# Attention and expert layer: Gelu with its bias from PSUM, bias columns copied ahead, 17 batches summed beside the last tiles

### Which function is being tuned?

```python
x = x + xattn(layernorm(x), ctx, ctx, ...)      # 16 heads, 77 keys
x = x + ffn(layernorm(x), ...)

def ffn(x, Wp, sim_matrix, temperature, W1, b1, W2, b2):
    ...
    top_v, top_i = jax.lax.top_k(gate_scores, 2)
    gate_probs = jax.nn.softmax(top_v, axis=-1)
    comb = jnp.sum(jax.nn.one_hot(top_i, E) * gate_probs[..., None], axis=-2)
    h = jax.nn.gelu(jnp.einsum('bsd,edf->ebsf', x, W1) + b1[:, None, None, :], approximate=False)
    eo = jnp.einsum('ebsf,efd->ebsd', h, W2) + b2[:, None, None, :]
    return jnp.einsum('ebsd,bse->bsd', eo, comb)
```

### Which lines change?

- Gelu is no longer one 128x512 pass over `h` in SBUF. Four 128x128 passes read the W1 product from PSUM and add b1 as a per-partition bias operand. `h` and the 128x512 addition on VectorE are gone; VectorE instead copies the 4 bias columns of tile j+2 into `b1c` (two buffers).
- `hT` has four buffers instead of two. TensorE's W1 product waits for Gelu of tile j-1 where it waited for `h`.
- ScalarE still copies the weight block of tile j+2 first and then does Gelu of tile j, both behind the W1 product of tile j.
- VectorE sums 17 batches beside the last 11 tiles (two or one a tile) instead of 11, and batches 17 to 23 right behind the last tile. GpSimd and ScalarE take part only in the sums of the last 8 batches.
- The outputs of the first four groups of batches are stored before the last results are loaded; the last loads are spread over two queues by k instead of by group; ScalarE's queue stores the last group.
- The pacing memsets of the last three tiles are dropped, and the last give-back doesn't wait for pacing.
- The combined table of both bias offsets (`bias_at`, `tab_b`) is gone; the offsets are worked out from `tab_w`. Other hunks, left out here, only adapt declarations and semaphore counts to that.

```diff
--- before
+++ after
@@ -62,12 +61,12 @@
     PTT = 64
-    EARLY = 11
-    LATER = 3
+    SUMMED = (2, 2, 1, 2, 1, 2, 1, 2, 1, 2, 1)
+    SUMS_FROM = N_TILES - len(SUMMED)
     POOL_OF_8 = (2, 5, 7)
-    assert NB % 4 == 0 and PART % 4 == 0 and max(PART_TILES) + AHEAD <= PTT
+    assert NB % 4 == 0 and PART % 4 == 0 and max(PART_TILES) <= PTT
     assert HG * SK <= 512 and HG == 4
-    TT = N_TILES + AHEAD
+    TT = N_TILES
     assert (NE - 1) * FC < 32
@@ -204,8 +201,8 @@
         xtT = sb("xtT", [P, 2, P])
-        h = sb("h", [P, 2, F])
-        hT = sb("hT", [P, 2, F])
+        b1c = sb("b1c", [P, 2, FC])
+        hT = sb("hT", [P, 4, F])
         eo = sb("eo", [P, FRING, D])
@@ -214,7 +211,7 @@
-            return b >= EARLY and b % 8 in POOL_OF_8
+            return b >= PART and b % 8 in POOL_OF_8
@@ -273,6 +270,11 @@
             for k in range(TOPK):
+                eng.dma_start(ys[:, c, k, :, :], res[c, k]).then_inc(y_loaded[c], 16)
+        def late_results(eng, k):
+            all_returned(eng, N_TILES)
+            for c in range(PART // CH, NB // CH):
                 eng.dma_start(ys[:, c, k, :, :], res[c, k]).then_inc(y_loaded[c], 16)
@@ -404,10 +406,10 @@
                     load_results(sp, j - late)
-            all_returned(sp, N_TILES)
-            load_results(sp, PART // CH)
-            for c in range(LATER, NB // CH):
+            for c in range(sum(SUMMED) // CH):
+                store(sp, c)
+            late_results(sp, 0)
+            for c in range(sum(SUMMED) // CH, NB // CH - 1):
                 store(sp, c)
@@ -562,12 +564,14 @@
                 after_tile(pool, FE["eo_ready"], j)
-                after_tile(pool, FE["paced"], j - 2)
+                if not known(j) or j < N_TILES - 1:
+                    after_tile(pool, FE["paced"], j - 2)
                 settled(pool)
...
                                              ).then_inc(returned[r], 16)
-                nc.gpsimd.memset(pace[:, m % 2, :], 0.0).then_inc(FE["paced"], 1)
+                if not known(j) or j < N_TILES - 3:
+                    nc.gpsimd.memset(pace[:, m % 2, :], 0.0).then_inc(FE["paced"], 1)
@@ -581,10 +585,9 @@
             steps(pool, give_back, 0, N_TILES - 1, LOOPED, N_TILES - 2, FRING, between)
-            pool.nop(nofuse=True).then_inc(all_given, 1)
-            for c in range(NB // CH):
+            for c in range(PART // CH, NB // CH):
                 mine = [b for b in range(c * CH, (c + 1) * CH) if on_pool(b)]
@@ -907,7 +910,7 @@
                     after_tile(pe, FE["w1c_ready"], j + 1)
-                    after_tile(pe, FE["h_ready"], j - 1)
+                    after_tile(pe, FE["act_ready"], j - 1)
                     for c in range(FC):
@@ -920,7 +923,7 @@
                     for c in range(FC):
-                        last = nc.tensor.matmul(ps_s[:, 2 + r, 0:D], hT[:, r, c * P:(c + 1) * P], w2s[:, bass.ds(e + c * D, D)],
+                        last = nc.tensor.matmul(ps_s[:, 2 + r, 0:D], hT[:, (m - 1) % 4, c * P:(c + 1) * P], w2s[:, bass.ds(e + c * D, D)],
                                                 start=(c == 0), stop=(c == FC - 1))
@@ -1143,9 +1146,13 @@
                 if has(j, 0, N_TILES):
-                    after_tile(act, FE["h_ready"], j)
-                    after_tile(act, FE["down_done"], j - 2)
-                    nc.scalar.activation(hT[:, r, :], h[:, r, :], ACT.Gelu).then_inc(FE["act_ready"], 1)
+                    after_tile(act, FE["up_done"], j)
+                    after_tile(act, FE["b1c_ready"], j)
+                    after_tile(act, FE["down_done"], j - 4)
+                    for c in range(FC):
+                        last = nc.scalar.activation(hT[:, m % 4, c * P:(c + 1) * P], ps_s[:, r, c * P:(c + 1) * P], ACT.Gelu,
+                                                    bias=b1c[:, r, c:c + 1])
+                    last.then_inc(FE["act_ready"], 1)
@@ -1169,17 +1176,11 @@
-            act.wait_ge(p_step, 3)
-            for c in range(PART // CH):
-                weigh(c)
-            all_returned(act, N_TILES)
-            for c in range(PART // CH + 1, NB // CH):
-                load_results(act, c)
-            for c in range(LATER):
-                store(act, c)
+            late_results(act, 1)
             act.wait_ge(p_step, 6)
...
                 weigh(c)
+            store(act, NB // CH - 1)
@@ -1604,14 +1597,24 @@
+            def sum_batches(a, z):
+                if a == 0:
+                    for stage in range(3):
+                        chances(0, stage)
+                    dve.wait_ge(p_step, 3)
+                for b in range(a, z):
+                    if b % CH == 0:
+                        after_y(dve, b // CH)
+                    first_sum(b)
+                for b in range(a, z):
+                    second_sum(b)
             def tile(j, m):
-                t = j - 1 + AHEAD
-                if has(j, -1, N_TILES) or has(t, 0, N_TILES):
-                    both = dve.value_load(tab_b[0:1, t:t + 1] if known(t) else tab_b[0:1, bass.ds(t, 1)],
-                                          min_val=0, max_val=33 * (NE - 1) * FC)
-                    e1, e2 = both % 32, both // 32 * (D // FC)
                 if has(j, -1, N_TILES):
-                    q = (m - 1) % FRING
+                    q, t = (m - 1) % FRING, j - 1
+                    e = dve.value_load(tab_w[0:1, t:t + 1] if known(t) else tab_w[0:1, bass.ds(t, 1)],
+                                       min_val=0, max_val=(NE - 1) * F)
+                    e2 = e // FC
                     after_dma(dve, returned, j - 1 - FRING, q)
@@ -1621,30 +1624,20 @@
                     nc.vector.tensor_copy(xtT[:, r, :], ps_u[r][:, 0:P]).then_inc(FE["xtT_ready"], 1)
-                if known(j) and N_TILES - EARLY <= j < N_TILES:
-                    b = j - (N_TILES - EARLY)
-                    if b == 0:
-                        dve.wait_ge(p_step, 3)
-                    if b % CH == 0:
-                        after_y(dve, b // CH)
-                    first_sum(b)
-                    if b > 0:
-                        second_sum(b - 1)
                 if has(j, 2, N_TILES):
-                    r = m % 2
+                    r, n = m % 2, j + 2
+                    e = dve.value_load(tab_w[0:1, n:n + 1] if known(n) else tab_w[0:1, bass.ds(n, 1)],
+                                       min_val=0, max_val=(NE - 1) * F)
                     after_tile(dve, FE["act_ready"], j)
-                    after_tile(dve, FE["up_done"], j + 2)
-                    nc.vector.tensor_tensor(h[:, r, :].rearrange("p (c t) -> p c t", c=FC),
-                                            ps_s[:, r, :].rearrange("p (c t) -> p c t", c=FC),
-                                            b1T[:, bass.ds(e1, FC)].unsqueeze(2).to_broadcast([P, FC, P]), ALU.add
-                                            ).then_inc(FE["h_ready"], 1)
+                    settled(dve)
+                    nc.vector.tensor_copy(b1c[:, r, :], b1T[:, bass.ds(e // P, FC)]).then_inc(FE["b1c_ready"], 1)
+                if known(j) and SUMS_FROM <= j < N_TILES:
+                    sum_batches(sum(SUMMED[:j - SUMS_FROM]), sum(SUMMED[:j - SUMS_FROM + 1]))
...
                     second_norm(NP - 1, NP - 1)
-                elif 0 <= j < 3:
-                    chances(0, j)
                 elif j == 3:
@@ -1665,17 +1658,17 @@
                 elif j == LOOPED:
-                    dve.wait_ge(tab_ready, 5)
-            steps(dve, tile, -3, N_TILES, LOOPED, N_TILES - EARLY - 1, FRING, between)
+                    dve.wait_ge(tab_ready, 2)
+            steps(dve, tile, -3, N_TILES, LOOPED, SUMS_FROM - 1, FRING, between)
+            sum_batches(sum(SUMMED), PART)
             for stage in range(3):
                 chances(1, stage)
-            dve.wait_ge(all_given, 1)
-            second_sum(EARLY - 1)
-            for c in range(EARLY // CH, NB // CH):
-                mine = [b for b in range(c * CH, (c + 1) * CH) if b >= EARLY and not on_pool(b)]
+            dve.wait_ge(p_step, 6)
+            for c in range(PART // CH, NB // CH):
+                mine = [b for b in range(c * CH, (c + 1) * CH) if not on_pool(b)]
                 after_y(dve, c)
```

More of the change, by code:

```diff
@@ L56, in xattn_moe_kernel @@
     N_ZEROS = 3
-    AHEAD = 3
     AFTER = 3
@@ L195, in xattn_moe_kernel @@
         tab_w = sb("tab_w", [1, TT], i32)
-        bias_at = sb("bias_at", [1, TT])
-        tab_b = sb("tab_b", [1, TT], i32)
         tab_r = sb("tab_r", [1, TT], i32)
@@ L250, in xattn_moe_kernel @@
         E = {n: sem(n) for n in names}
-        cnt_done, cnt_copied, tab_step, cols_ready, rows_ready, again_ready, again_T, skip_ready, tab_ready, p_step, bias_step = (
+        cnt_done, cnt_copied, tab_step, cols_ready, rows_ready, again_ready, again_T, skip_ready, tab_ready, p_step = (
             sem(n) for n in ("cnt_done", "cnt_copied", "tab_step", "cols_ready", "rows_ready", "again_ready", "again_T", "skip_ready",
```

(20 more changed lines are left out.)

### What did one profiled run look like?

The page is one execution under the profiler, slowest core; times in us unless marked ns, Lnnn a source line. Parts: engine busy times, 40 slices in busy tenths (PEclk is TensorE's granted clock), DMA queues, the critical chain, the costliest instruction groups (busy, mean ns, idle before and its releaser), DMA issues.

```text
span 388.9 us, 14132 instructions
## 1 busy us (share of the span) xinstructions
PE 346.3 (89%) x3564; PEld 294.4 (76%) x3565; DVE 304.3 (78%) x972; ACT 291.9 (75%) x846; POOL 277.2 (71%) x493
## 2 busy tenths in 40 slices
PE   4899999999999999999987689999999999999700
PEld 3476777777777768777765579999999999999700
DVE  6468999999999999999999746676666666668773
ACT  3589999999999999999988446666566666666611
POOL 5513467787777777777753657789999888798872
PEclk9999999999999999999999959999999999999965
DMA  3120233123330311120000131222222222249155
GB/s 90 43 62 21 76 92 99 50 77 99 96 93 25 96 42 42 50 70 28 22 23 24 51 71 42 72 65 78 79 77 79 74 69 69 68 141 289 34 150 173
DMA packets 42570, 29.19 MB, mean 75 GB/s; under 512 B 5443, under 2 KB 39311, under 8 KB 42528
## 3 DMA queue, kind: packets, MB, share of 16 engines
q1 hardware_dynamic: 34848, 18.60, 17.7%
q0 software_dynamic: 4320, 8.53, 6.6%
q10 hardware_dynamic: 3360, 1.57, 1.4%
HBM read 17.53 MB, written 11.62 MB: 75 GB/s over the span
## 4 chain that ended last, share of the span: by engine, by line
PE 61%; DVE 20%; issue 8%; DMA 3%; ACT 3%; DVEq 2%; POOL 1%; ACTq 0%; POOLq 0%; SPq 0%
PE ps_s L912 17%; PE ps_s L923 15%; PE ps_t L635 7%; PE ps_o L646 4%; PE ps_s L619 4%; DVE sums L1217 3%; PE ps_s L609 3%; DVE mx L1200 2%; DVE rows L1285 2%; PE ps_t L905 2%; PE ps_x L666 1%; DMA ys<-results 1%; PE ps_o L716 1%; PE ps_o L660 1%; PE ps_x L705 1%
## 5 line engine op out<-in xcount | busy, mean ns | idle before, releaser
L567 POOL DMA_INDIRECT results<-eo,didx x71 | 70.9, 999 | 21.4 <-POOL didx L556 9.6
L452 POOL DMA_INDIRECT lists<-rows,slots x64 | 66.9, 1045 | 18.0 <-issue 16.5
L912 PE MATMUL ps_s<-xtT,w1c 128*128 128x128 f32 x568 | 78.2, 282 | 0.9 <-DVE xtT L1623 0.9
L923 PE MATMUL ps_s<-w2s,hT 128*128 x568 | 75.5, 276 | 0.3 <-ACT hT L1148 0.3
L963 ACT ACTIVATE pT<-ps_t 77x512 f32<-77x512 f32 x128 | 73.9, 594 | 2.5 <-PE ps_t L635 2.5
L635 PE MATMUL ps_t<-identf,pr 128*77 128x128 f32 x512 | 74.3, 279 | 0.4 <-ACT pT L963 0.3
L912 PEld LDWEIGHTS ps_s<-xtT,w1c 128*128 128x128 f32 x568 | 71.5, 198 | 1.9 <-DVE xtT L1623 1.8
L1144 ACT ACTIVATE w1c<-w1s 128x512 f32 x71 | 44.8, 631 | 35.1 <-PE ps_s L912 34.0
L923 PEld LDWEIGHTS ps_s<-w2s,hT 128*128 128x128 f32 x568 | 69.5, 193 | 0.5 <-issue 0.5
L1637 DVE TENSOR_TENSOR h<-ps_s,b1T 128x512 f32<-128x512 f32 x71 | 49.1, 691 | 25.4 <-PE ps_s L912 23.5
L635 PEld LDWEIGHTS ps_t<-identf,pr 128*77 128x77 f32 x512 | 60.3, 150 | 6.4 <-issue 4.7
(11 more groups left out here) (211 smaller groups left out, 616.7 us busy)
## 6 DMA issues: line engine op xcount, KB each, us to landing
xt<-lists SPq DMA_DIRECT2D x71, 66.0 KB
ys<-results SPq DMA_DIRECT2D x14, 256.0 KB, 4.2
xin<-in_x_dram SPq DMA_DIRECT2D x16, 128.0 KB
w1s<-in_L_ffn_W_dram SPq DMA_DIRECT2D x8, 256.0 KB, 3.2
w2s<-in_L_ffn_W_dram SPq DMA_DIRECT2D x8, 256.0 KB, 3.5
out_dram<-x SPq DMA_DIRECT2D x5, 256.0 KB, 6.6
cin<-in_ctx_dram SPq DMA_DIRECT2D x16, 77.0 KB
results<-eo,didx POOLq DMA_INDIRECT x71
```

The lines of the kernel that those rows point to most:

```text
L452: nc.gpsimd.indirect_dma_start(lists, bass.IndirectOffsetOnAxis(ap=slots[:, r, s * TOPK + k:s * TOPK + k + 1], axis=0), rows[:, r, s, k, : ...
L567: nc.gpsimd.indirect_dma_start(results, bass.IndirectOffsetOnAxis(ap=didx[:, r:r + 1], axis=0), eo[:, r, :], None, bounds_check=TOPK * NTO ...
L912: last = nc.tensor.matmul(ps_s[:, r, c * P:(c + 1) * P], w1c[:, r, c * P:(c + 1) * P], xtT[:, r, :], start=True, stop=True)
L923: last = nc.tensor.matmul(ps_s[:, 2 + r, 0:D], hT[:, r, c * P:(c + 1) * P], w2s[:, bass.ds(e + c * D, D)], start=(c == 0), stop=(c == FC - 1))
```

### What were the times without the change?

| what | value |
| --- | --- |
| median of 3 runs | 389.55 us (387.22 to 389.56) |
| the profiled execution | 390.72 us |
| its span in the profile | 388.9 us, mean granted TensorE clock 0.966 |
| TensorE busy | 346.3 us (89%) |
| VectorE busy | 304.3 us (78%) |
| ScalarE busy | 291.9 us (75%) |
| GpSimd busy | 277.2 us (71%) |
| start of the last give-back | 370.54 us |

### What was expected?

The prediction took TensorE, at 1.88 us a tile, to bound the expert stage, with ScalarE just keeping up and the gain at the end. Sum: 389.5 - 1.2 - 0.5 - 0.3 + 0.5 = 388.0 us, between 384 and 395.

### Did it help?

New time over old: 1.037, so slower.

The kernel after takes 404.08 us (median of 10 runs, 402.07 to 404.36), the kernel before in the same session 389.53 us (10 runs). The ratio is 1.037, with a 95% interval of 1.034 to 1.041: the change makes the kernel slower by 14.5 us. The span of the profiled execution grew from 388.9 to 402.9 us.

What follows compares the result with a forecast made beforehand.

Steps and rivals of the forecast that it cites:

- The step that failed: Expert stage, VectorE: dropping the 128x512 bias add gains nothing on the path, as TensorE sets the pace and VectorE idles.
- The term for ScalarE (0 to 1 us): Expert tiles: one copy and four Gelus take 1.89 us against TensorE's 1.88, so ScalarE just keeps up, costing 0 to 1 us.
- The form: ScalarE's weighing of a batch, 386 ns each and 0.29 us start to start, taken as nearest to the four 128x128 Gelus.
- The other side, a ScalarE cycle over TensorE's: Expert tiles: Gelus not overlapping, 0.1 to 0.3 us more a tile, 395 us at 0.12; slower by over 1% 0.30.
- The last give-back, 1.2 us earlier: Kernel's end: without the last pacing memsets and with Gelu straight behind the matmuls, it starts about 1.2 us before 370.54 us.
- The loads of the last results, 0.5 us: Kernel's end, last give-back to first sum (8.1 us): early batches stored before, so loads share less, saving an estimated 0.5 us.
- the work behind them, 0.3 us: Kernel's end, behind the first sum on the last results: nearly the same, perhaps 0.3 us shorter.

### Why was the prediction wrong?

I predicted 388.0 us, between 384 and 395; it is 404.08 us. The main cause is a second register load a tile on VectorE, which the change adds where it replaces the combined table of offsets by two reads of `tab_w`. With both offsets read by one load again, and all else of the change kept, the kernel takes 389.64 us; with nothing but a second load added to the kernel before, it takes 400.62 us (2 runs) against 390.80.

- **The step that failed: "taking the 128x512 bias add off VectorE removes nothing from the path there; VectorE had idle time".** That the add itself was off the path is right. But I judged what VectorE could take by its busy time, and never put a price on the instruction the diff adds to it. In the trace after, VectorE's chain from one `eo` to the next is 1.96 us, of which 0.59 us between `xtT` and `b1c` and 0.66 us between `b1c` and `eo` go to the two loads: each is a record of 0.30 us, partly beside the arithmetic ahead, with 0.19 us of register arithmetic and shorter records behind it. In three tiles of eight the cycle is 2.2 to 2.55 us. The mean is 2.11 us a tile against TensorE's 1.90. Over tiles 24 to 56 that is 6.9 us. The Trainium skill says under "Perfetto Trace Analysis", section "Identifying the Most-Contended Engine", that for VectorE one should use the share of time busy to find the bottleneck; here the measurement differs and decides, as VectorE sets the pace while busy for 10.20 of 30 us.
- **The term for ScalarE (0 to 1 us) was nearly right.** I took 1.26 us for the four Gelus; they take 1.13 to 1.14 us, with 0.26 us from start to start. ScalarE's cycle is 1.89 us and it still waits 0.23 us of it for TensorE when VectorE is not in the way, so its own work is 1.66 us where I had 1.89. With one load tiles 24 to 56 take 60.7 us, as before, so the four Gelus cost nothing there. The form was the right neighbour: the Trainium skill, "ScalarE: Activation LUTs", section "What ACT_TABLE_LOAD costs", gives about 280 ns + 0.833 ns a column with a pointer bias, an estimate of 387 ns for 128 columns; the trace after has 369 ns, 18 ns less, and the measurement decides.
- **The other side, a ScalarE cycle over TensorE's, was the wrong rival.** With one 128x512 Gelu in place of the four the kernel takes 401.48 us and its tiles are no faster. I gave 395 us as the price of a slow ScalarE; the slow engine is VectorE.
- **The sums beside the last tiles had no term.** Two batches are four passes of about 0.26 us from start to start, 1.05 us a tile, on an engine that I had called idle. The second half of the change alone (the sums and the new end), on the kernel before, gives 395.63 us, 1.6% slower than without it: VectorE's cycle there is 2.54 us for two batches. With `h` gone and one load, the last 14 tiles cost 2.8 us more than before, 0.8 us of it in the one tile where the gate weights are now also worked out (2.84 against 2.03 us); with two loads they cost 8.1 us more.
- **The last give-back, 1.2 us earlier: the mechanism is there, the gain is not.** From the last `eo` to the last give-back are 1.11 us instead of 2.48, so 1.4 us gained. But the last two `eo` now come 1.72 and 1.82 us after the one ahead, where they came 0.97 and 1.05 us apart, as sums stand between them: 1.5 us lost. The change with one load shows what is left: its last give-back is at 370.02 us, 0.5 us earlier than before.
- **The loads of the last results, 0.5 us, and the work behind them, 0.3 us.** From the last give-back to the first sum the gain is 1.7 us; from there to the end 1.4 us are lost again: ScalarE waits for the last four batches' results until 2.2 us after the first sum (391.25 to 393.43 us), where before all six of its passes ran in one go from 0.06 us after the first sum, and GpSimd's last sum behind it ends 5.2 us after the first sum and not 3.8. Together 0.3 us (18.36 to 18.08 us) where I had 0.8. With one load the two are 1.3 us gained and 0.7 us lost.

So the whole of the change without the second load comes to no difference (0.999, 0.995 to 1.003), near the 388.0 us I had summed; the second load, which I left out, is worth 14.4 us. That nearness is in part luck: neither the 2.8 us of the last tiles nor the 1.8 us that tiles 0 to 24 gain with one load (47.1 against 48.9 us) were in my sum. What stays open is how much of a load's cost is the load and how much the register arithmetic behind it, as every run changes both together, and why the three tiles behind the loop's branch take longer than the other five.

### What carries over to other kernels?

Price every instruction that a diff adds to an engine, the ones that aren't counted as busy too: a register load is not free because its engine is idle two thirds of the time. Add up the engine's whole cycle of a tile from one start to the next, gaps included, and compare that with the pace of the stage; an engine whose queue heads the chain of waits is the limit, whatever its busy share. Where two offsets come from one table, one packed load and some arithmetic on registers can be worth more than all the rest of a change.

### What did the runs show of the hardware that I had not expected?

- A register load costs VectorE's sequencer time and not its arithmetic. Its record is 0.30 us (median of 71) and runs beside the arithmetic ahead of it: 300.04 to 300.34 us, with `xtT` at 300.01 to 300.29 us. Behind it come 0.19 us of register arithmetic and shorter records, and the instruction that needs the value starts 0.84 to 0.86 us after the load did. Without a load between them, `xtT` and `b1c` start 0.19 us apart and overlap. TensorE's and ScalarE's queues have one such load a tile too, of 0.30 and 0.28 us; with one load on VectorE, TensorE is busy for 30.00 of 30 us all the same.
- Two loads next to each other don't share that cost: with both ahead of `eo` the tiles take 2.09 us, with one of them between `xtT` and `b1c` 2.11 us.
- TensorE's busy time hides a slower pace. It is 29.81 of 30 us in a window with 245 matmuls and 30.00 us in one with 271, at full clock both times; the count shows the 10%, the busy share doesn't.
